# Narrower value columns, 32x64 array tiles for the mapped keys, and a new order in the feed-forward part

**Profiler page.** How to read it: one execution, slowest core, us unless ns; L and a number is a source line. 1 busy time by engine, 2 the same in 40 slices (tenths; PEclk the granted TensorE clock), 3 DMA queues, 4 the chain that set the end, 5 groups by cost and what they waited for, 6 DMA issues and landing times.

```text
span 1286.0 us, 29170 instructions
## 1 busy us (share of the span) xinstructions
PE 1243.1 (97%) x12579; PEld 978.0 (76%) x12579; DVE 779.4 (61%) x1326; ACT 543.0 (42%) x926; POOL 258.1 (20%) x239
## 2 busy tenths in 40 slices
PE   7999999999999999999999999999979999999987
PEld 6898989989898998889899888888644454444443
DVE  5155526536662752665375356535698888888884
ACT  4454454534334343433434343343444444444442
POOL 1011102101110110111111011112144334433431
PEclk9999999999999999999999999999999999999999
DMA  6335423332232323223232323252534443444432
GB/s 182 97 109 162 120 65 108 94 89 65 79 99 56 101 71 88 65 84 106 61 88 67 88 68 94 85 155 76 184 88 103 102 112 91 107 109 101 97 72 66
DMA packets 182458, 123.85 MB, mean 96 GB/s; under 512 B 123258, under 2 KB 148378, under 8 KB 182202
## 3 DMA queue, kind: packets, MB, share of 16 engines
q1 hardware_dynamic: 182330, 121.98, 34.7%
HBM read 79.87 MB, written 19.40 MB: 77 GB/s over the span
## 4 chain that ended last, share of the span: by engine, by line
PE 71%; DVE 21%; ACT 4%; issue 2%; DMA 1%; SPq 0%; ACTq 0%; POOL 0%; DVEq 0%
PE m_banks L1214 16%; PE m_banks L1215 15%; PE m_banks L1216 15%; PE bank L1315 7%; PE m_banks L1358 7%; DVE um L1038 4%; DVE u L1034 4%; PE bank L1291 3%; DVE hround L1025 3%; PE m_banks L1447 2%; PE bank L1331 2%; ACT sg L759 2%; DVE h L1014 2%; DVE bn L1000 1%; DVE hs L1015 1%
## 5 line engine op out<-in xcount | busy, mean ns | idle before, releaser
L1214 PE MATMUL m_banks<-ctxT_hi,wkT_hi 128*128 128x362 f32 x512 | 172.4, 337 | 1.7 <-DVE wkT_lo L893 1.2
L785 ACT ACTIVATE kT_qT<-m_banks,bias_col 128x361 f32<-128x361 f32 x128 | 71.9, 564 | 240.0 <-PE m_banks L1216 238.3
L1126 DVE SCALAR_TENSOR_TENSOR vones<-m_banks,maskT,bv_masked 128x512 f32<-128x512 f32 (+1 forms) x96 | 71.9, 749 | 163.8 <-PE m_banks L1216 163.8
L1215 PE MATMUL m_banks<-ctxT_lo,wkT_hi 128*128 128x362 f32 x512 | 168.7, 329 | 0.0
L1216 PE MATMUL m_banks<-ctxT_hi,wkT_lo 128*128 128x362 f32 x512 | 168.3, 329 | 0.0
L913 DVE TENSOR_TENSOR ctxT_lo<-bank,ctxT_hi 128x512 fp32r<-128x512 f32 (+1 forms) x95 | 62.7, 660 | 173.2 <-ACT ctxT_hi L685 173.0
L1214 PE MATMUL m_banks<-wvT_hi,ctxT_hi 128*128 128x512 f32 (+1 forms) x384 | 157.6, 410 | 0.0
L597 POOL TENSOR_TENSOR bv_masked<-bv_bc,maskT 128x1536 f32<-128x1536 f32 x32 | 89.8, 2808 | 326.0 <-DVE vones L1126 320.9
L1216 PE MATMUL m_banks<-wvT_hi,ctxT_lo 128*128 128x512 f32 (+1 forms) x384 | 151.2, 394 | 0.0
L1215 PE MATMUL m_banks<-wvT_lo,ctxT_hi 128*128 128x512 f32 (+1 forms) x384 | 151.2, 394 | 0.0
L1474 PE MATMUL m_banks<-wgvT,hT 128*128 128x512 bf16 x560 | 130.0, 381 | 21.5 <-DVE u L1034 21.5
(11 more groups left out here) (144 smaller groups left out, 2252.0 us busy)
## 6 DMA issues: line engine op xcount, KB each, us to landing
w_stage<-in_L_ffn_w_gv SPq DMA_DIRECT2D x32, 512.0 KB, 4.1
ctx_nat<-in_ctx SPq DMA_DIRECT2D x31, 512.0 KB, 5.0
w_stage<-in_L_ffn_w_out SPq DMA_DIRECT2D x16, 512.0 KB, 4.3
ctx_nat<-in_ctx SPq DMA_DIRECT2D x32, 210.0 KB, 5.3
attn_scratch<-attn_sb SPq DMA_DIRECT2D x32, 200.0 KB, 3.9
attn_in<-attn_scratch SPq DMA_DIRECT2D x25, 256.0 KB, 3.2
x_in<-in_x SPq DMA_DIRECT2D x25, 256.0 KB, 3.8
out_dram<-o_sb SPq DMA_DIRECT2D x25, 256.0 KB, 2.3
```

The lines of the kernel that those rows point to most:

```text
L785: nc.scalar.activation(kT[:, c, :], m_bank(("kt", r, c))[:, 0:SK], ACT.Identity, bias=bias_col[:, 1, c:c + 1]).then_inc(kt_ok, 1)
L1126: nc.vector.scalar_tensor_tensor(vones[0:n, j, HD:HD + NH * HD], m_bank(("v", r, j))[0:n, :], maskT[0:n, j, b:b + 1], bv_masked[0:n, j, :] ...
L1214: nc.tensor.matmul(out_, lh, rh, start=(k == 0), stop=False)
L1215: nc.tensor.matmul(out_, lh, rl, start=False, stop=False)
```

**Starting point.**

| what | value |
|---|---|
| time, median of three | 1289.47 us |
| profiled execution: its time, its span | 1287.79 us, 1286.0 us |
| TensorE busy (x instructions) | 1243.1 us, 97% (x12579) |
| VectorE busy | 779.4 us, 61% |
| ScalarE, GpSimd busy | 543.0 us, 258.1 us |
| the chain that ended last, by engine | PE 71%, DVE 21%, ACT 4%, issue 2%, DMA 1% |
| idle of TensorE ahead of the gate and value products, waiting for VectorE's `u` | 21.5 us and 5.4 us |

**Reference program.**

```python
q, k, v = heads(layernorm(x), Wq, bq), heads(ctx, Wk, bk), heads(ctx, Wv, bv)
q_prime = relu(einsum('bhnd,fd->bhnf', q, Wqf))
k_prime = relu(einsum('bhnd,fd->bhnf', k, Wkf)) * mask
kv = einsum('bhnf,bhne->bhfe', k_prime, v)
k_sum = sum(k_prime, axis=2)
out = einsum('bhmf,bhfe->bhme', q_prime, kv) / (einsum('bhmf,bhf->bhm', q_prime, k_sum) + 1e-8)
x = x + tanh(g_xattn) * (out @ Wo.T + bo)
# feed-forward: both products with 8-bit activations and ternary weights
h = layernorm(x); h = h * rsqrt(mean(h*h) + EPS) * w_norm
value, gate = split(bitlinear(h, w_gv)); u = value * silu(gate)
x = x + tanh(g_ffn) * (h + bitlinear(u, w_out))
```

**Change tried.**

- `kv`: the moving operand of a head is its 32 value columns and one mask column (33 instead of 64). `kv_copy` brings the result back to the old layout with two ScalarE instructions, the second of which spreads the one column over 32. GpSimd writes one column per head instead of two blocks of 32.
- `mapped_keys`: the stationary operand has at most 64 tokens instead of up to 128, so a batch has 192 products on 32x64 tiles of the array instead of 96 on 32x128. The order is by chunk of the keys, and each chunk is waited for alone.
- Feed-forward: VectorE takes the first `products` of the tile before ahead of `out_row`, ScalarE the `silu` for it ahead of `h_bf16`; GpSimd's work for the next tile waits for the end of `rounded`. For the last three tiles the gate and value products come after the last projection, with the other engines in that order.
- Opening: the small loads go to ScalarE's queue, the biases come by a TensorE transpose, the query weights are transposed later.

The core of the diff:

```diff
     F4 = HPC * FD
-    VROW = HD + NH * HD + HD
...
-            vones = sb("vones", [P, NT, VROW])
+            vones = sb("vones", [P, NT, NH * HV])
...
-            def v_and_ones(j, n, h, ones_first):
-
-                lo, apart = (0, HD + h * HD) if ones_first else (HD + h * HD, NH * HD - h * HD)
-                return bass.AP(vones, (j * VROW + lo), [[NT * VROW, n], [apart, 2], [1, HD]])
+            SMALL_LOADS = 5
+
+            def value_columns(j, n):
+
+                return vones[0:n, j, :].rearrange("p (h e) -> p h e", e=HV)[:, :, 0:HD]
+
+            def one_columns():
+
+                return vones[:].rearrange("p j (h e) -> p j h e", e=HV)[:, :, :, HD]
...
-                    sp.dma_start(bias_col[:, 1, :], a["L0_xattn_bk"].rearrange("(c p) -> p c", p=P),
-                                 allow_slow_non_contiguous=True).then_inc(small_ld, 16)
-                    for i, n in enumerate(("L0_xattn_Wqf", "L0_xattn_Wkf")):
-                        sp.dma_start(fmap_nat[:, i, :].rearrange("f (h d) -> f h d", h=HPC),
-                                     a[n].rearrange("f (o d) -> f o d", o=1).to_broadcast((FD, HPC, HD))).then_inc(small_ld, 16)
-                    sp.dma_start(mask_nat, a["mask_BxS2_ff1"]).then_inc(small_ld, 16)
-                    sp.dma_start(bias_col[:, 0, :], a["L0_xattn_bq"].rearrange("(c p) -> p c", p=P),
-                                 allow_slow_non_contiguous=True).then_inc(small_ld, 16)
-                    sp.dma_start(gates[:, 0:1], a["g_xattn"].partition_broadcast(P)).then_inc(bv_ld, 16)
-                    sp.dma_start(gates[:, 1:2], a["g_ffn"].partition_broadcast(P)).then_inc(bv_ld, 16)
+                    sp.dma_start(gates[:, 0:1], a["g_xattn"].partition_broadcast(P)).then_inc(gates_ld, 16)
+                    sp.dma_start(gates[:, 1:2], a["g_ffn"].partition_broadcast(P)).then_inc(gates_ld, 16)
...
 
                         powers(t)
                         if t + 1 < NTILE:
+                            pool.wait_ge(ln, (t + 1) * LN_STEPS)
                             lo_part(t + 1)
                             x_part(t + 1)
...
-                        pool.tensor_copy(vones[:, :, 0:HD], mask_of(b, HD)).then_inc(ones_ok, 1)
-                        pool.tensor_copy(vones[:, :, HD + NH * HD:VROW], mask_of(b, HD)).then_inc(ones_ok, 1)
+                        pool.tensor_copy(one_columns(), mask_of(b, NH)).then_inc(ones_ok, 1)
...
+                    def round_u(t):
+
+                        pool.wait_ge(us_ok, t + 1)
+                        if t:
+                            pool.wait_ge(uq_ok, 2 * t)
+                        for w in range(2):
+                            half = slice(w * HID // 2, (w + 1) * HID // 2)
+                            pool.tensor_scalar(uround[:, half], u[:, half], us[:, 3:4], ROUND, ALU.mult, ALU.add
+                                               ).then_inc(uround_ok, 1)
+
+                    for i in range(2, NTILE - 1):
+                        round_u(i - 2)
+                        front(i)
+                    front(NTILE - 1)
+                    for t in range(NTILE - 3, NTILE):
+                        round_u(t)
 
...
                     def kv_copy(b):
                         act.wait_ge(kv_mm, b + 1)
-                        nc.scalar.activation(kv_sb[:].rearrange("f p e -> f (p e)"), kv_bank(b)[:], ACT.Copy).then_inc(kv_ok, 1)
+                        src = kv_bank(b)[:, 0:NP * HV].rearrange("f (i w e) -> f i w e", w=2, e=HV)
+                        pairs = [[NP * 2 * HD, P], [4 * HD, NP // 2]]
+                        nc.scalar.activation(bass.AP(kv_sb, 0, pairs + [[3 * HD, 2], [1, HD]]), src[:, :, :, 0:HD], ACT.Copy)
+                        nc.scalar.activation(bass.AP(kv_sb, HD, pairs + [[HD, 2], [1, HD]]),
+                                             src[:, :, :, HD:HV].to_broadcast((P, NP // 2, 2, HD)), ACT.Copy).then_inc(kv_ok, 1)
...
                     base_row(2)
                     silu(1, 3)
 
-                    for i in range(3, NTILE):
-                        if active(i, -1):
-                            take_in(i + 1)
+                    for i in range(3, NTILE - 2):
+                        take_in(i + 1)
                         u_bf16(i - 2, 0)
                         u_bf16(i - 2, 1)
+                        silu(i - 1, 0)
+                        if i == 3:
+                            silu(i - 1, 1)
                         h_bf16(i)
-                        silu(i - 1, 0)
+                        if i > 3:
+                            silu(i - 1, 1)
                         base_row(i)
-                        for j in range(1, JB):
-                            silu(i - 1, j)
-                    for j in range(JB):
-                        silu(NTILE - 1, j)
+                        silu(i - 1, 2)
+                        silu(i - 1, 3)
+                    take_in(NTILE - 1)
+                    u_bf16(NTILE - 4, 0)
+                    u_bf16(NTILE - 4, 1)
+                    h_bf16(NTILE - 2)
+                    base_row(NTILE - 2)
+                    silu(NTILE - 3, 0)
+                    silu(NTILE - 3, 1)
+                    h_bf16(NTILE - 1)
+                    base_row(NTILE - 1)
+                    silu(NTILE - 3, 2)
+                    silu(NTILE - 3, 3)
                     for t in range(NTILE - 2, NTILE):
-                        u_bf16(t, 0)
-                        u_bf16(t, 1)
+                        for j in range(JB):
+                            silu(t, j)
+                        u_bf16(t - 1, 0)
+                        u_bf16(t - 1, 1)
+                    u_bf16(NTILE - 1, 0)
...
-                                nc.vector.scalar_tensor_tensor(vones[0:n, j, HD:HD + NH * HD], m_bank(("v", r, j))[0:n, :],
-                                                               maskT[0:n, j, b:b + 1], bv_masked[0:n, j, :], ALU.mult, ALU.add
+                                nc.vector.scalar_tensor_tensor(value_columns(j, n), m_bank(("v", r, j))[0:n, :].rearrange("p (h e) -> p h e", e=HD),
+                                                               maskT[0:n, j, b:b + 1], bv_masked[0:n, j, :].rearrange("p (h e) -> p h e", e=HD),
+                                                               ALU.mult, ALU.add
...
                         nc.vector.scalar_tensor_tensor(o_sb[:, t % 2, :], out_bank(t)[:], c2[:, t % UN:t % UN + 1],
                                                        base[:, t % UN, :], ALU.mult, ALU.add).then_inc(o_ok, 1)
 
-                    for i in range(3, NTILE):
+                    for i in range(3, NTILE - 1):
                         residual_norm(i)
+                        if i == 3:
+                            products(i - 1, 0)
+                            products(i - 1, 1)
                         weighted(i)
                         scales(i)
                         rounded(i)
-                        if i < NTILE - 1:
-                            out_row(i - 3)
+                        if i > 3 and i < NTILE - 2:
+                            products(i - 1, 0)
+                        out_row(i - 3)
+                        if i < NTILE - 2:
+                            for j in range(1 if i > 3 else 2, JB):
+                                products(i - 1, j)
+                            u_scale(i - 1)
+                    residual_norm(NTILE - 1)
+                    products(NTILE - 3, 0)
+                    weighted(NTILE - 1)
+                    scales(NTILE - 1)
+                    products(NTILE - 3, 1)
+                    rounded(NTILE - 1)
+                    products(NTILE - 3, 2)
+                    products(NTILE - 3, 3)
+                    u_scale(NTILE - 3)
+                    for t in range(NTILE - 2, NTILE):
                         for j in range(JB):
-                            products(i - 1, j)
-                        u_scale(i - 1)
-                    for j in range(JB):
-                        products(NTILE - 1, j)
-                    u_scale(NTILE - 1)
+                            products(t, j)
+                        u_scale(t)
                     for t in range(NTILE - 4, NTILE):
                         out_row(t)
...
@@ -1312,10 +1362,10 @@
                                 for q in range(2):
                                     h = 2 * p + q
                                     c, k = divmod(h, HPC)
-                                    last = nc.tensor.matmul(
-                                        kv_bank(b)[q * FD:(q + 1) * FD, p * 2 * HD:(p + 1) * 2 * HD].rearrange("f (a e) -> f a e", a=2),
-                                        kmap[0:n, kmap_tile(b, j), (k * KC + c) * FD:(k * KC + c + 1) * FD],
-                                        v_and_ones(j, n, h, ones_first=p % 2), start=(j == 0), stop=(j == NT - 1))
+                                    f0 = (k * KC + c) * FD
+                                    last = nc.tensor.matmul(kv_bank(b)[q * FD:(q + 1) * FD, p * HV:(p + 1) * HV],
```

(117 more changed lines are left out.)

17 lines of the change are left out of this document (9 added, 8 removed).

**Effect.** The changed kernel takes 1334.47 us (median of four, 1320.86 to 1341.04) against 1289.52 us. It is slower by 45 us, where 1250 us was forecast.

What follows compares the result with a forecast made beforehand. The prediction took TensorE, busy for 97% of the span, to bound the kernel. It summed 1289.5 - 20 (feed-forward part, last tiles, opening) - 20 (batches) = 1249.5 us and predicted 1250 us, range 1225 to 1285.

Steps and rivals of the forecast that it cites:

- the small products of the batches: Mapped keys and kv in the batches: 0.6 to 0.7 us less per batch, 20 us over 32.
- the feed-forward part, the last tiles and the opening: Feed-forward part: 0.8 us over some 21 tiles, 17 us; last three tiles and opening: 3 us more.
- the same load could take half the time: Mapped keys, tiles 0 and 1: with pairs about every 10 ns, from 1.88 to about 1.3 us.
- The dense stretch was to become 0.6 to 0.7 us shorter: Each batch: gain from mapped keys on tiles 0 and 1 plus 0.1 us from kv's narrower moving operand.
- The rival named: Batches: issue of pairs limits at 22 ns, 192 pairs take 4.2 instead of 2.7 us, ending at 1317 us; slower given 0.13.
- the narrow columns save little: kv in each batch: its 64 stationary columns stay at 30 ns, so the narrower moving operand saves 0.1 us.
- the feed-forward order: Feed-forward tiles: VectorE's first product goes first, removing 0.82 us of TensorE idle per tile; 17 us over some 21 tiles.
- The last tiles: End of the feed-forward part: the last three tiles, together with the opening, were to gain 3 us.

**Why the prediction was wrong.**

The forecast was 1250 us, faster by 40 us: 20 us from the small products of the batches and 20 us from the feed-forward part, the last tiles and the opening. The kernel became slower by 45 us. A pair below is one weight load and its product on TensorE. The dense stretch of a batch is the one in which small products follow each other, the mapped keys, `kv` and the attention product: 224 pairs before, 320 after.

- **The main cause: TensorE outran the supply of its instructions, and its clock fell behind the pauses.** From the second to the thirtieth batch the profiled execution of the changed kernel takes 56.2 us more (839.66 against 783.51 us). With the mapped keys alone put back on 32x128 tiles, 96 products instead of 192 a batch, the same stretch takes 784.62 us and the kernel 1285.45 us. The 25 pauses in the mapped keys and `kv` stand whole multiples of 126.36 pairs apart, the size of a 16 KB piece of instructions, and each ends 2.2 to 2.9 us after such a piece starts on the instruction queue.
- **The two halves of the loss.** With `kv` back at 64 columns and the mapped keys still in small tiles, the kernel takes 1312.33 us and the stretch 810.95 us: the pauses alone cost 27.4 us net of what the mapped keys gain. The other 839.66 - 810.95 = 28.7 us goes with the lower clock: 85 us of the stretch lie at half clock instead of 7 us, TensorE is busy 30.3 us longer with as many products (812.60 against 782.33 us), and its idle time is nearly the same (27.1 and 28.6 us). In these batches it took both: the narrow columns without pauses kept the full clock, and most pauses with wide columns kept it too.
- **The step that failed: "the same load could take half the time, if TensorE can start a pair about every 10 ns".** The condition was nearly met: 128 weight loads took 1.47 us, 11.5 ns each. The prediction took the spacing of pairs as the only limit on more and shorter products, and put the delivery of 320 pairs, and the clock behind a stop of TensorE, at nothing without a reason. What the runs show in its place: at 23 of the 25 pauses 3.1 to 4.1 us passed from the first product of one piece of instructions to the first of the next, 25 to 32 ns a pair, and the changed dense stretch asks for a pair every 19 ns. The trace before had a warning but no proof: its dense stretch used a pair every 30 ns, and no two of its pieces start less than 3.28 us apart (26 ns a pair).
- **A term that was too large.** The dense stretch was to become 0.6 to 0.7 us shorter. Most batches without a pause take 6.13 to 6.35 us instead of 6.64 us, 0.3 to 0.5 us less.
- **The Trainium skill on this.** "Runtime: NRT & Kernel Launch", section "Instruction fetch mechanics", says that instructions are fetched in blocks of 16 KiB, 256 instructions, and that the cost of crossing a block is "mostly hidden". The traces agree on the block; on the cost, it was hidden at 30 ns a pair in the kernel before and not at 19 ns, where 25 crossings cost 0.4 to 4.9 us each. The measurement decides.
- **The rival named was the wrong mechanism.** It put a slower outcome at 1317 us by a limit of 22 ns on the start of each pair. The mapped keys start twice as fast as that; what is slow is a pause between pieces, not the pair. That its time is near the measured one is luck.
- **Right: the narrow columns save little.** 0.1 us a batch was allowed. `kv`'s weight loads take 2.88 us with either width, and with the mapped keys on 32x128 tiles the stretch of batches takes 784.62 us with 33 columns and 784.78 us with 64.
- **Right, but half given back: the feed-forward order.** A tile takes 13.16 us instead of 14.13 us, 0.97 us less where about 0.8 us was forecast. The last tiles were put on the side of the gain and lose 8.2 us between the 21st and the 22nd product back to 512 columns: the last projection waits 3.84 us for GpSimd, and TensorE is busy 4.6 us longer with the same work at a mean clock of 0.88. From the first gate product to the end the part takes 359.2 us instead of 368.9 us, 9.7 us less. With the feed-forward part and opening alone the kernel takes 1282.49 us, 7 us less than before.
- **The sum, by the two profiled executions.** 56.2 us more from the second to the thirtieth batch, 5.7 us more from there to the first gate product (with a pause of 4.8 us in it), 9.7 us less in the feed-forward part, 1.1 us more in the opening: 53.3 us, the difference of the two spans (1339.3 - 1286.0). The medians differ by 45 us, since the profiled execution after is 6.6 us over its median and the one before 1.7 us under it.

**What to carry to other kernels.**

Before splitting small products further, count pairs of weight load and product over the time of the stretch in which they follow each other, and hold that beside the spacing of the instruction pieces: here a piece of some 126 pairs was followed by the next in 3.1 to 4.1 us, 25 to 32 ns a pair, while 30 ns was asked for before and 19 ns after. At 30 ns there was little to spare: with the mapped keys put back on 32x128 tiles two pauses were left, of 2.2 and 0.56 us. A long wait called "issue" in the middle of one loop of products, with no semaphore behind it, can be such a pause; see whether its places lie a fixed number of instructions apart, and whether it ends at a fixed time behind a piece of the instruction queue. And where work is moved, ask first which wait it was covering: here eight transposes had covered ScalarE's copy of the last keys (26.6 us of waits when they were moved behind the mapped keys), and the gate products had covered GpSimd's operand of the last projection (3.84 us).

**What was not expected of the hardware.**

- Weight loads on 32x64 tiles start every 11.5 ns (128 in 1.47 us), less than half of the 29 ns on 32x128 tiles, with one product each.
- Halving the moving columns of `kv`, 64 to 33, left its pace at 2.88 us for 96 pairs on 128x64 tiles.
- While TensorE worked off dense pairs, the next piece of instructions started 0.75 to 1.5 us after it had gone over to the piece in hand, and could be used only 1.2 to 1.6 us after its transfer had ended (23 of 25 pauses).
- The clock fell to its lower level behind pauses of 1.1 to 2.1 us when `kv` had 33 moving columns (11 of 13 such pauses under 3 us), and not behind pauses of 1.2 to 2.7 us when it had 64 (none of 9). The columns alone do not settle it: with 64 columns and the mapped keys on 32x128 tiles a pause of 2.2 us in the first batch was followed by half clock, and with 33 columns and the transposes behind the mapped keys 31 waits of TensorE of 0.9 us ahead of the first mapped key were not, save one with a pause of 3.8 us close behind it. What decides it stays open.
- VectorE's rounding of a tile took 1.57 us beside GpSimd's work and 0.49 us with that work moved behind it.
